# GNN layer on one core: the gathers of source rows are issued without waiting for earlier gathers to land

## The chip, the cores and the metric

One core of a Trainium2 chip (trn2) runs the whole program. The time is the device time of one execution in microseconds; the figure for a kernel is the median of several runs. A traced run also has a span, from its first to its last recorded instruction.

## What is computed

The layer works on 3125 nodes with 128 features and 50,000 edges sorted by destination. Each edge has one of 16 types, each node one of 8.

```python
h = jnp.maximum(_layernorm(x, axis=-1), 0.0)
hW = jnp.einsum('nd,tdf->tnf', h, W_edge) + b_edge[:, None, :]
msg = hW[etypes, src]
seg = dst * T + etypes
counts = segment_sum(ones, seg)
msg = msg / counts[seg][:, None]
agg = segment_sum(msg, dst)
hN = jnp.einsum('nd,tdf->tnf', h, W_node) + b_node[:, None, :]
out = x + relu(hN[ntypes, arange(N)] + agg)
```

## The kernel before

**Data.** `h` is kept as two float16 parts side by side, 256 columns, in SBUF (`hh`) and in device memory (`h_table`). Sums run over raw `h` rows per (destination, edge type); the edge matrices are applied afterwards to the sums. `cnt_table` and `rc_table` hold the counts and their reciprocals.

**Tiles, pairs, blocks.** The edges form 391 tiles of 128. Two tiles are a pair, and there are `PAIRS` = 196. Eight pairs (`PPB`) go with one block of 128 destination nodes, and there are `NB` = 25 blocks. For each tile the source rows of its 128 edges are brought to SBUF: one indirect DMA on POOL's queue, here called a gather, moves 128 rows of 512 bytes from `h_table` into one slot of `G`. `G` has 70 slots, 2 for each of `BODY + LATE` = 35 pairs. Of each block's 16 tiles one (`is_fetched`, the second tile of the block's last pair) isn't gathered: PE multiplies one-hots with `hh` (`pe_fetch`, L276) and ACT copies the result into `G` (`act_fetch`, L283). So there are 368 gathers, 15 a block in the steady part.

**PE.** `sums` (L693) does four matmuls a pair, `G` against a one-hot of (type, destination), into one of four banks `acc`. It waits for the two gathers of the pair, for the one-hots of DVE (L964) and for the bank to be added. Between the pairs stand parts of the block before: `pe_out_node` (L328, L330), `pe_out_edge` (L337, 16 float32 matmuls after the third and 16 after the fourth pair), `pe_fetch` after the fifth to the seventh, `pe_node` (L317).

**DVE.** For each pair it makes the one-hots three pairs ahead (L964) and adds the bank to the ring `S` (`add`, L973). In three pairs of a block it makes the one-hots of the fetched tile (`dve_fetch`, L267, float16). At the end of a block `dve_scale` (L353, float32, 128x2048) multiplies the block's sums in `S` by `rcb`. Once in four blocks L1019 and L1023 wrap the ring.

**SP.** After each `dve_scale`, `sp_load_rc` (L247) loads the reciprocals of the block after the next, spread over all partitions: 1 MB.

**POOL.** After the constants it issues the gathers in the order of the pairs and does nothing else. Six go out ahead of the test on the data. For the rest, the loop waits for two things: from pair 35 on, for the pair that used the slot 35 pairs earlier (`pair_mm`; PE raises it by `BODY` = 32 at the start), and before every gather, number `n`, for the landing of gather `n - NEAR`, with `NEAR` = 3. Each gather raises one of `TURN` = 8 semaphores `landed`, used in turn, by 16; `wait_landed` knows from `n` the value to wait for. PE waits on the same semaphores. `issuing` is raised before each gather and nobody waits for it here.

The instructions stay on their engines and in their order under the change, so the lines quoted are those below.

Of the kernel before, what the change touches and what calls it, by code (L numbers as in the profile page):

```python
# [25 lines left out]
def gnn_layer(nc, x, src, dst, etype, ntype, w_edge, b_edge, w_node, b_node, out):  # L26
# [16 lines left out]
    RING = 4 * P  # L43
    PPB = 8
    LATE = 3
    NEAR = 3
    BODY = 4 * PPB
    ITERS = (PAIRS - LATE) // BODY
    assert PAIRS - LATE - ITERS * BODY == 1 and NB == 4 * ITERS + 1 and R * W <= 512
    AHEAD = 128  # L50
    TURN = 8
    H_SCALE = 4096.0
    MID = NB * P // 2
    assert MID <= 2048
# [18 lines left out]
    with ctx:  # L73
# [6 lines left out]
        def sem(name):  # L80
            return ctx.enter_context(nc.semaphore(name))
# [127 lines left out]
        issuing = sem("issuing")  # L209
        landed = [sem(f"landed{m}") for m in range(TURN)]  # L210
        oh_ready = sem("oh_ready")
# [163 lines left out]
        def slot_of(pair):  # L375
            return (pair + BODY) % (BODY + LATE)

        def is_fetched(pair, a):
            return a == 1 and pair != PAIRS - 1 and pair >= LATE and (pair - LATE) % PPB == PPB - 1

        def gathers_upto(pair, a):

            return 2 * pair + a - sum(is_fetched(p, 1) for p in range(pair))

        def wait_landed(engine, n):

            engine.wait_ge(landed[n % TURN], 16 * (n // TURN + 1))

        def gather(pool, slot, index, done):
            nc.gpsimd.indirect_dma_start(  # L390
                out=G[:, slot, :], out_offset=None, in_=h_table[:, :],
                in_offset=bass.IndirectOffsetOnAxis(ap=index, axis=0)).then_inc(done, 16)
# [67 lines left out]
        @block.gpsimd  # L460
        def _(pool):
            nc.gpsimd.memset(ones[:, :], 1.0)
            nc.gpsimd.memset(zcol[:, :], 0.0)
            nc.gpsimd.memset(id32[:, :], 0.0).then_inc(consts, 1)
            nc.gpsimd.memset(bias[:, :], 0.0).then_inc(consts, 1)
            pool.wait_ge(consts, 1)
            nc.gpsimd.affine_select(out=id32[:, :], in_=id32[:, :], compare_op=ALU.not_equal, fill=1.0,
                                    base=0, pattern=[[-1, P]], channel_multiplier=1).then_inc(consts, 1)
            pool.wait_ge(consts, 3)
            nc.gpsimd.tensor_copy(id16[:, :], id32[:, :]).then_inc(consts, 1)  # L470
            with nc.allow_low_precision(reason="integers up to 2048 are exact in float16"):
                nc.gpsimd.iota(iota[:, :], pattern=[[1, R * P + 1]], base=0, channel_multiplier=0,
                               allow_small_or_imprecise_dtypes=True)
            nc.gpsimd.iota(pair16[:, :], pattern=[[16, PAIRS]], base=0, channel_multiplier=0,
                           allow_small_or_imprecise_dtypes=True).then_inc(consts, 1)
            pool.wait_ge(consts, 5)
            nc.gpsimd.iota(kcol[32:64, :], pattern=[[0, 1]], base=0, channel_multiplier=1,
                           allow_small_or_imprecise_dtypes=True).then_inc(consts, 1)
            pool.wait_ge(consts, 6)
            nc.gpsimd.iota(node_col[:, :], pattern=[[P, NB]], base=-MID, channel_multiplier=1,  # L480
                           allow_small_or_imprecise_dtypes=True)
            nc.gpsimd.memset(S[:, :, :], 0.0).then_inc(zeroed_s, 1)
            nc.gpsimd.memset(bsel[0:64, :], 0.0).then_inc(zeroed_s, 1)

            pool.wait_ge(src_ready, 1)
            pool.wait_ge(h_stored, 16 * 5)
            for j in range(LATE):
                for a in range(2):
                    gather(pool, 2 * (BODY + j) + a, src_t[:, 2 * j + a:2 * j + a + 1],
                           landed[2 * j + a])  # L490
            pool.wait_ge(flag_ready, 1)
            bad = pool.value_load(flag[0:1, 0:1], min_val=0, max_val=FLAG_MAX)
            pool.wait_ge(mask_ready, 1)
            with pool.If(bad < 1):
                for n in range(2 * LATE - NEAR):
                    wait_landed(pool, n)
                for pair in range(LATE, PAIRS):
                    if pair >= LATE + BODY:

                        pool.wait_ge(pair_mm, pair - LATE + 1)  # L500
                    for a in range(2):
                        if not is_fetched(pair, a):
                            n = gathers_upto(pair, a)
                            wait_landed(pool, n - NEAR)
                            pool.sem_inc(issuing, 1)  # L505
                            gather(pool, 2 * slot_of(pair) + a, src_t[:, 2 * pair + a:2 * pair + a + 1], landed[n % TURN])
            with pool.Else():
                for s in range(0, NB, SEG):
                    with pool.Fori(0, min(SEG, NB - s) * NT) as n:
                        pool.wait_ge(g_src, s * NT + n + 1)  # L510
                        pool.sem_inc(issuing, 1)
                        gather(pool, 0, src_s[:, 0:1], g_rows[s // SEG])
                        pool.wait_ge(g_rows[s // SEG], (n + 1) * 16)
# [601 lines left out]
```

## Time and profile before

| | before |
|---|---|
| median of 3 runs | 618.34 us (616.22 to 618.54) |
| the profiled execution | 615.49 us |
| its span | 613.6 us |
| POOL busy | 407.5 us |
| PE busy | 431.4 us |
| DVE busy | 362.1 us |
| ACT busy | 172.6 us |
| mean granted TensorE clock | 0.904 |

A gather's entry on POOL is the time in which its descriptors are made, not that of the transfer. "Idle before" is the time in which the engine did nothing ahead of an instruction, with what ended it; a wait can be put down to the wrong releaser, or to "issue" where no releaser was found.

### The profile page before, as it was taken

To read this page: it belongs to the slowest core of one execution; us is meant where nothing else is said; L and a number is where in the kernel's file an instruction comes from. 1 tells how busy PE (TensorE), PEld (TensorE's weight loads), DVE (VectorE), ACT (ScalarE), POOL (GpSimd) and SP (SyncE) were. 2 spreads that over 40 slices of the span, in tenths; PEclk is the share of its full clock that TensorE was granted. 3 is DMA by queue.
4 is the path that set the end of the run, shared out by engine and by line. 5 is a ranking of instruction groups with operands and counts; after the bars stand their busy time and mean duration, and the time that the engine had idled before them with its cause. 6 is when DMAs were issued, how large, how long until landed. Compare 5 with 4: busy or idle time off the path is not lost.

```text
span 613.6 us, 9756 instructions
## 1 busy us (share of the span) xinstructions
PE 431.4 (70%) x3143; PEld 350.3 (57%) x3143; DVE 362.1 (59%) x913; ACT 172.6 (28%) x402; POOL 407.5 (66%) x384
## 2 busy tenths in 40 slices
PE   0259839975877676876676676766687586687597
PEld 0259628864666464665464565555566465466377
DVE  5966779866546546645545545646555556555543
ACT  2922424423123303213303303213302312312300
POOL 8077784676766666766766765766776677677760
PEclk9999969989978978988988977988987997987989
DMA  5541155333233313223313323223323323323310
GB/s 151 145 114 49 45 144 185 118 110 117 57 115 118 110 61 113 84 95 112 116 55 110 104 69 111 95 84 113 124 57 107 121 57 108 120 60 104 117 49 12
DMA packets 32497, 60.35 MB, mean 98 GB/s; under 512 B 7416, under 2 KB 22836, under 8 KB 29236
## 3 DMA queue, kind: packets, MB, share of 16 engines
q1 hardware_dynamic: 19372, 34.83, 16.8%
q0 software_dynamic: 11776, 24.14, 13.5%
q10 hardware_dynamic: 1296, 0.71, 0.5%
q8 instruction: 28, 0.46, 0.3%
q14 instruction: 25, 0.20, 0.1%
HBM read 56.01 MB, written 3.65 MB: 97 GB/s over the span
## 4 chain that ended last, share of the span: by engine, by line
DMA 59%; PE 15%; issue 15%; POOL 6%; DVE 2%; ACT 1%; SPq 1%; POOLq 0%; DVEq 0%; ACTq 0%
DMA G<-h_table,src_t 58%; POOL G L390 6%; PE out_ps L337 6%; PE acc L693 5%; PE misc L276 2%; DMA xs<-in_x_dram 1%; PE out_ps L328 1%; ACT union_a L543 1%; PE misc L337 1%; SPq L402 1%; PE node_ps L317 1%; POOLq L505 0%; DVE bsel L907 0%; PE misc L328 0%; PE out_ps L330 0%
## 5 line engine op out<-in xcount | busy, mean ns | idle before, releaser
L390 POOL DMA_INDIRECT G<-h_table,src_t x368 | 393.9, 1070 | 188.7 <-DMA G<-h_table,src_t 120.4
L693 PE MATMUL acc<-oh,G 128*128 128x384 f16 (+1 forms) x784 | 147.6, 321 | 145.9 <-issue 92.6
L973 DVE TENSOR_TENSOR S<-S,acc 128x384 f32 x196 | 108.3, 552 | 200.4 <-PE acc L693 200.0
L693 PEld LDWEIGHTS acc<-oh,G 128*128 128x128 f16 x784 | 74.9, 105 | 208.9 <-issue 132.8
L337 PE MATMUL out_ps<-w_all,union_a 128*128 128x128 f32 x768 | 120.7, 324 | 0.0
L337 PEld LDWEIGHTS out_ps<-w_all,union_a 128*128 128x128 f32 x768 | 117.0, 241 | 0.7
L964 DVE TENSOR_SCALAR oh<-iota,seg 128x224 f16<-128x224 f16 (+1 forms) x396 | 101.8, 309 | 10.3 <-issue 10.3
L283 ACT ACTIVATE G<-misc 128x256 f16<-128x256 f32 x24 | 9.2, 383 | 309.7 <-PE misc L276 309.7
L276 PE MATMUL misc<-hh,union_c 128*128 128x256 f16 x600 | 78.1, 275 | 0.0
L276 PEld LDWEIGHTS misc<-hh,union_c 128*128 128x128 f16 x600 | 59.0, 99 | 5.7
L296 ACT ACTIVATE dg<-id,wmask 128x128 f16<-128x128 f16 x200 | 60.7, 385 | 0.0
L309 ACT ACTIVATE S<-zcol 128x2048 f32<-128x2048 f32 x23 | 43.9, 1909 | 59.5 <-DVE union_a L353 59.5
L353 DVE TENSOR_TENSOR union_a<-S,union_b 128x2048 f32<-128x2048 f32 (+1 forms) x25 | 56.1, 2246 | 0.9
L267 DVE TENSOR_TENSOR union_c<-src_r,union_d 128x1024 f16<-128x1024 f16 (+1 forms) x72 | 51.1, 710 | 2.5
L328 PE MATMUL out_ps<-w_all,hN 128*128 128x128 f32 x384 | 48.8, 282 | 0.0
L328 PEld LDWEIGHTS out_ps<-w_all,hN 128*128 128x128 f32 x384 | 46.3, 197 | 0.0
L673 PE MATMUL acc<-union_c 128*16 128x44 f16 x392 | 31.0, 256 | 6.9 <-DVE union_c L931 6.9
L673 PEld LDWEIGHTS acc<-union_c 128*16 128x16 f16 x392 | 30.8, 114 | 7.0 <-DVE union_c L931 7.0
L317 PE MATMUL node_ps<-dg,hh 128*128 128x512 f16 x100 | 26.1, 384 | 0.0
L304 ACT ACTIVATE hN<-node_ps 128x1024 f32<-128x1024 f32 x25 | 25.0, 1000 | 0.0
L641 PE MATMUL acc<-id,union_b 128*128 128x128 f32 x12 | 2.8, 419 | 17.1 <-DVE union_b L837 17.1
L317 PEld LDWEIGHTS node_ps<-dg,hh 128*128 128x128 f16 x100 | 9.9, 99 | 6.8 <-issue 0.6
(97 smaller groups left out, 171.6 us busy)
## 6 DMA issues: line engine op xcount, KB each, us to landing
union_b<-rc_table SPq DMA_DIRECT2D x25, 1024.0 KB, 4.7
G<-h_table,src_t POOLq DMA_INDIRECT x368, 2.5
h_table<-hh SPq DMA_DIRECT2D x5, 320.0 KB, 2.6
src_row<-in_src_dram SPq DMA_DIRECT2D x24, 64.0 KB, 3.0
out_dram<-os SPq DMA_DIRECT2D x24, 64.0 KB
xs<-in_x_dram SPq DMA_DIRECT2D x4, 320.0 KB, 5.4
w_all<-in_L_gnn_W_node_dram SPq DMA_DIRECT2D x1, 512.0 KB
xs<-in_x_dram SPq DMA_DIRECT2D x1, 256.0 KB
```

What stands on the lines that cost most here:

```text
L267: nc.vector.tensor_tensor(fetch[:, first:end, :], src_r16[:, p:p + 1, :].to_broadcast([P, end - first, P]), node_of[:, first:end, :], ALU. ...
L276: last = nc.tensor.matmul(misc[:, 0:2 * D], fetch[:, k, :], hh[:, k, :], start=(k == 0), stop=(k == NB - 1))
L296: last = nc.scalar.activation(dg[:, p, k, :], id16[:, :], ACT.Copy, scale=wmask[:, bass.ds(b, 1), k])
L309: nc.scalar.activation(S[:, :, r * P:(r + 1) * P], zeros3, ACT.Copy).then_inc(zeroed, 1)
L328: nc.tensor.matmul(into[0:rows, 0:D], hN[:, p, k, 0:rows], w_all[:, R + k, :], start=(k == 0), stop=False)
L337: last = nc.tensor.matmul(into[0:rows, 0:D], Sn[:, p, t, 0:rows], w_all[:, t, :], start=False, stop=(t == R - 1))
L353: nc.vector.tensor_tensor(Sn[:, p, :, 0:rows], S[:, :, r * P:r * P + rows], rcb[:, p, :, 0:rows], ALU.mult).then_inc(scaled, 1)
L390: nc.gpsimd.indirect_dma_start(out=G[:, slot, :], out_offset=None, in_=h_table[:, :], in_offset=bass.IndirectOffsetOnAxis(ap=index, axis=0 ...
L673: last = nc.tensor.matmul(bank[0:R, v * WQ:(v + 1) * WQ], tcnt[:, q, :, 4 * v + a], ncnt[:, q, :, 4 * v + a], start=(a == 0), stop=(a == 3))
L693: last = nc.tensor.matmul(window[:, :, 0:w], G[:, 2 * g_slot + a, part * D:(part + 1) * D], oh[:, o, a, 0:R * w].rearrange("p (t n) -> p t ...
L964: last = nc.vector.tensor_scalar(oh[:, o, a, 0:width], iota_w[:, 0:width], cols[:, a:a + 1], None, ALU.is_equal)
L973: nc.vector.tensor_tensor(span, span, acc[bank][:, 0:R * W].rearrange("p (t n) -> p t n", n=W), ALU.add).then_inc(s_add, 1)
```

## The change

POOL no longer waits for the landing of gather `n - 3`, nor for the landings of the first three ahead of the loop. The wait for the slot (`pair_mm`) stays. There are 70 landing semaphores in place of 8, one for each slot count, so two gathers in flight don't share one. `issuing` is raised once for each pair from pair 35 on. PE's waits name the new semaphores and mean the same.

```diff
     LATE = 3
-    NEAR = 3
     BODY = 4 * PPB
...
-    TURN = 8
+    TURN = 2 * (BODY + LATE)
...
             with pool.If(bad < 1):
-                for n in range(2 * LATE - NEAR):
-                    wait_landed(pool, n)
                 for pair in range(LATE, PAIRS):
                     if pair >= LATE + BODY:

                         pool.wait_ge(pair_mm, pair - LATE + 1)
+                        pool.sem_inc(issuing, 1)
                     for a in range(2):
                         if not is_fetched(pair, a):
                             n = gathers_upto(pair, a)
-                            wait_landed(pool, n - NEAR)
-                            pool.sem_inc(issuing, 1)
                             gather(pool, 2 * slot_of(pair) + a, src_t[:, 2 * pair + a:2 * pair + a + 1], landed[n % TURN])
```

## Rows read from the trace of the kernel before

**Rows 1.** The page: span, and each engine's busy time, share and instructions.
```profile
span 613.6 us, 9756 instructions
PE 431.4 (70%) x3143; PEld 350.3 (57%) x3143; DVE 362.1 (59%) x913; ACT 172.6 (28%) x402; POOL 407.5 (66%) x384
```
**Rows 2.** The chain of waits that ended last, shares of the span by engine.
```profile
DMA 59%; PE 15%; issue 15%; POOL 6%; DVE 2%; ACT 1%; SPq 1%; POOLq 0%; DVEq 0%; ACTq 0%
```
**Rows 3.** Groups: line engine op out<-in xcount | busy us, mean ns | idle before, releaser.
```profile
L390 POOL DMA_INDIRECT G<-h_table,src_t x368 | 393.9, 1070 | 188.7 <-DMA G<-h_table,src_t 120.4
L267 DVE TENSOR_TENSOR union_c<-src_r,union_d 128x1024 f16<-128x1024 f16 (+1 forms) x72 | 51.1, 710 | 2.5
```
**Rows 4.** Waits of POOL: who <- releaser: us in total, times, longest us.
```profile
POOL G L390 <- DMA G<-h_table,src_t: 120.4, 211, 2.8
POOL G L390 <- issue: 47.7, 149, 2.5
POOL G L390 <- PE acc L693: 4.3, 6, 2.4
```
**Rows 5.** Timeline, first gathers: start us, us, engine line op [idle before <-releaser].
```profile
34.55 0.94 POOL L390 DMA_INDIRECT G<-h_table,src_t  x1 [0.30 <-DVEq L910]
35.80 0.95 POOL L390 DMA_INDIRECT G<-h_table,src_t  x1 [0.30 <-issue]
...
40.50 1.00 POOL L390 DMA_INDIRECT G<-h_table,src_t  x1 [1.26 <-DMA G<-h_table,src_t]
```
**Rows 6.** Timeline, one block from its scaling to the next.
```profile
143.08 2.29 DVE L353 TENSOR_TENSOR union_a<-S,union_b 128x2048 f32<-128x2048 f32 x1
...
143.82 2.37 POOL L390 DMA_INDIRECT G<-h_table,src_t  x1 [0.48 <-issue]
...
145.40 0.33 SPq L247 DMA_DIRECT2D union_b<-rc_table  x1
...
150.74 0.68 PE L693 MATMUL acc<-oh,G 128*128 128x384 f16 x4 [3.40 <-DMA G<-h_table,src_t]
151.25 3.38 PE L337 MATMUL out_ps<-w_all,union_a 128*128 128x128 f32 x16
151.25 0.94 POOL L390 DMA_INDIRECT G<-h_table,src_t  x1 [2.38 <-DMA G<-h_table,src_t]
...
155.21 1.96 PE L337 MATMUL out_ps<-w_all,union_a 128*128 128x128 f32 x16
...
159.31 0.68 PE L693 MATMUL acc<-oh,G 128*128 128x384 f16 x4 [0.64 <-issue]
...
161.83 0.68 PE L693 MATMUL acc<-oh,G 128*128 128x384 f16 x4 [0.97 <-issue]
...
165.49 2.31 DVE L353 TENSOR_TENSOR union_a<-S,union_b 128x2048 f32<-128x2048 f32 x1
```
**Rows 7.** DMA issues: kernel's transfer, count, KB each, median us to landing.
```profile
union_b<-rc_table SPq DMA_DIRECT2D x25, 1024.0 KB, 4.7
G<-h_table,src_t POOLq DMA_INDIRECT x368, 2.5
```
**Rows 8.** Timeline, scalings of two blocks while gathers lay ready.
```profile
108.88 2.29 DVE L353 TENSOR_TENSOR union_a<-S,union_b 128x2048 f32<-128x2048 f32 x1
122.52 2.29 DVE L353 TENSOR_TENSOR union_a<-S,union_b 128x2048 f32<-128x2048 f32 x1
```
**Rows 9.** Windows: us, busy of PE, PEld, DVE, ACT, POOL, clock, DMA share, GB/s.
```profile
100.00:125.00 25.00, 25.00 (x205) 21.02 (x204) 22.04 (x55) 9.48 (x23) 16.25 (x15) 1.00 0.34 118
```
**Rows 10.** Timeline, a gather that began just ahead of a scaling.
```profile
256.05 0.95 POOL L390 DMA_INDIRECT G<-h_table,src_t  x1 [0.30 <-DMA G<-h_table,src_t]
256.10 2.29 DVE L353 TENSOR_TENSOR union_a<-S,union_b 128x2048 f32<-128x2048 f32 x1
257.59 1.62 POOL L390 DMA_INDIRECT G<-h_table,src_t  x1 [0.60 <-DMA G<-h_table,src_t]
```
**Rows 11.** Timeline, the last gather, 294 after the one at 151.25.
```profile
596.10 0.94 POOL L390 DMA_INDIRECT G<-h_table,src_t  x1 [0.30 <-issue]
```

## The prediction

> **What bounds the kernel now.** I read the chain of waits first. It gives 59% of the span to DMA, nearly all of it gathers [rows 2], though the page shows POOL busy for 407.5 us of 613.6 [rows 1]. So either the transfers or the rate at which POOL hands them over sets the pace. The groups part it: 368 gathers keep POOL for 393.9 us, 1.07 us each, and it sits idle for 188.7 us ahead of them [rows 3]. What is that idle time? The first gathers, which wait for no landing, start 1.25 us apart: 0.94 us of work and 0.30 us in which nothing runs [rows 5]. That 0.30 stands ahead of nearly every gather, whatever releaser is named. It is the floor between two gathers, and the change doesn't touch it: it was there without a wait.
>
> The timeline of one block shows the rest [rows 6]. From 151.25 on, gathers go out every 1.25 us, and PE takes a pair every 2.5 us, with idle time of 0.64 and 0.97 us ahead of its sums: PE follows POOL. Around the end of the block two things hold POOL up. First, the scaling on DVE (L353) starts at 143.08, and the gather that starts at 143.82 takes 2.37 us in place of 0.94. Second, SP issues the 1 MB load of reciprocals at 145.40; that lands after 4.7 us, where a gather takes 2.5 [rows 7]. The gather of 143.82 lands behind it, near 151, and POOL, allowed three in flight, sits idle for 2.38 us until then.
>
> Is PE or DVE near its own limit? Early on gathers lay ready, and two scalings are 122.52 - 108.88 = 13.64 us apart [rows 8], with PE busy without a gap at the full clock of 2.4 GHz [rows 9]. In the steady part 294 gathers go out between 151.25 [rows 6] and 596.10 [rows 11]: 1.513 us each, 22.7 us for a block of 15. PE and DVE need 13.6, POOL alone sets 22.7.
>
> **What the change removes.** The landing waits. 211 waits of 120.4 us are put down to gathers landing [rows 4]; less the floor of 211 x 0.30 = 63.3 that leaves 57.1 us. Two of them run under a scaling that would have held POOL anyway; I put these at 2.8 us, and keep 54.3 us. The rows named "issue" (47.7 - 149 x 0.30 = 3.0) and PE (4.3 - 6 x 0.30 = 2.5) hold two waits of over 2 us, one of them under a scaling; I leave them where they are. If all of it went, the gain would be 57.1 + 3.0 + 2.5 = 62.6, which is the upper end. By block, 54.3 / 24 = 2.3 us: the 2.38 of the block shown [rows 6] less its floor, and small ones.
>
> Removed also are one wait and one increment for a gather on POOL's own queue. I cost them at nothing: the 0.30 us between two gathers is the same with and without them [rows 5, 6].
>
> **What it adds.** The slot wait was there before and is kept. It doesn't bind: POOL may lead by 35 pairs. At 108.88 us, where the scaling of the second block starts [rows 8], the sums of pair 18 are done; POOL, which starts to gather at about 30 us (six gathers and a first wait lie ahead of 40.50 [rows 5]), can have issued at most 79 / 1.25 = 63 gathers, which is pair 32. The lead is 14 pairs at most, and from there PE, at 13.6 us a block against POOL's 20 and more, closes in.
>
> What gets worse is cover. POOL idle for a landing pays nothing while DVE works on two SBUF inputs. Gathers take 393.9 us and would take 368 x 0.94 = 345.9 us at the duration of an undisturbed one [rows 5, 6], so such operations now cost 48.0 us. POOL was idle on landings for 54.3 of about 566 us of gathering, a tenth. If operations fall on gathers as they do now, the cost becomes 48.0 / 0.905 = 53.0, 5.0 us more. The bounds: 0 more, if the scaling starts just behind a gather's start, as at 256.10, where the gather kept its 0.95 us and the next one, at 257.59, took 1.62 [rows 10]; and for the other end see the last rival.
>
> The Trainium skill bears on this: its page "SBUF — State Buffer" (the section on the two sides of the memory) says that the port pair which VectorE and GpSimd share is an exclusive lock, that whichever starts first holds it for its whole instruction, and that the other is blocked. The gather of 143.82 agrees: it ends 0.8 us behind the scaling's end at 145.37. The scaling of 256.10, begun inside a gather, took its usual 2.29 us, so in that direction the trace does not show a block. By the rule a scaling could start up to a gather's length late; with 0.94 us more in PE's cycle, worked out below, the sum would be about 592 in place of 569, and the rule speaks for the first rival.
>
> **What is late next.** The 1 MB load still delays landings, and PE still waits for them at the third pair of a block (150.74, 3.40 us idle). But POOL no longer stops with it: three or four gathers land together, and PE can catch up. Its own cycle, starting with that stall: 150.74 - 143.08 = 7.7 us from scaling to third pair, then 165.49 - 150.74 = 14.75, less its idle 0.64 + 0.97, is 13.1: 20.8 us [rows 6]. POOL's block becomes 22.7 - 2.3 + 0.2 = 20.6. The two are nearly equal, but the stall is only full when PE has no reserve; any lead that POOL gains shortens it. So I take POOL's 20.6.
>
> **The sum.** 613.6 - 54.3 + 5.0 = 564.3 us of span. The end behind the last gather (613.6 - 596.1 = 17.5 us) [rows 1, 11] is unchanged. The profiled execution took 1.9 us more than its span: 566.2. It lies 2.85 us below the median of its three runs, so for the median I say 569.
>
> **The rivals.**
> - PE becomes the bound: the landing stall moves from POOL to PE and is not caught up. For it: the near equality above; and at the lower clock, 1.2 GHz, half an edge product takes 3.38 us, at the upper 1.96 [rows 6]. With both halves low the cycle is 20.8 + 1.4 = 22.2, a gain of only 24 x 0.5 = 12 us. Against it: an engine that is behind works without gaps, and in such a stretch the clock is full [rows 9]. Between the ends, about 24 x 1.3 = 31 us of gain: 587 us, within 569 and 606.
> - More is won: all 62.6 us go and no lock is added: 618 - 63 = 556 us.
> - The waits only change place: with more than three gathers in flight, generation itself waits for the queue to drain, a gather of 143.82 would be followed by ones of 2 to 3 us in place of 0.94, and the time is 618, the same. Nothing in the rows has over three in flight for long; the gathers behind a late landing took 0.94. By the page "Perfetto Trace Analysis" of the Trainium skill (DMA instruction, SWDGE), transfers may begin before generation ends, above all if more descriptors are made than the buffer holds.
> - Slower: without the pause, DVE's two-input operations fall on gathers in full. Place: every block. Price: scaling 2.29, three of L267 at 0.71 [rows 3], in all 4.4 us a block against 48.0 / 24 = 2.0 now: 24 x 2.4 = 58 us, more than the 54.3 gained. With the slowing of single gathers that follow, which I put at up to 0.02 us each (7 us), the time is 618 + 11 = 629. It decides above 2.3 us more of lock a block, or 0.15 us more for each of the 368 gathers. Against it: one phase that the trace shows costs little [rows 10]; all four at their worst in every block is unlikely.
>
> **How the numbers follow.** Forecast (POOL stays the bound, 569) 0.66; PE bound (587) 0.14; more is won (556) 0.07; waits change place 0.05; slower 0.05; 0.03 for a mixture that ends near the old time. The range: down to 553, the case of more gained with 3 us for the spread of runs; up to 597, which takes in most of the PE case. 0.5% (3 us) is about what a measurement can tell here. Faster: 0.66 + 0.14 + 0.07 = 0.87. Same: 0.05 + 0.02 = 0.07. Slower: 0.06.
>
> **What would show it.** On POOL: idle before gathers falls from 188.7 to some 130 us, the floor and the start; busy rises from 393.9 to about 399; the last gather starts near 547 in place of 596.1. Behind the gather caught by a scaling, the third gather comes 1.25 us after the second. PE's wait at the third pair stays or grows, and its next sums follow without gaps. The step on PE is wrong if POOL's gathers wait for `pair_mm`, or gathers lie landed for many us in the late blocks. The step on the queue is wrong if gathers of over 1.2 us stand where no DVE operation with two inputs runs. I am wrong on the cover if the mean gather is above 1.12 us.

## The result and the profile after

| | before | after |
|---|---|---|
| median of 10 runs each | 619.47 us | 561.68 us (558.8 to 565.82) |
| ratio after / before | | 0.906, 95% interval 0.902 to 0.911 |
| the profiled execution | 615.49 us | 562.61 us |
| its span | 613.6 us | 560.8 us |
| granted TensorE clock, mean | 0.904 | 0.865 |

The kernel is 9.4% faster. The clock isn't the cause: two executions of the changed kernel took 559.3 and 559.5 us at a mean granted clock of 0.852 and 0.911. The page of the changed kernel, in the same views as [rows 1, 2, 3]; every line number from the removed lines on is smaller, so L390 of before is L389 here, L353 is L352, L693 is L689, L337 is L336:

```profile
span 560.8 us, 9554 instructions
...
PE 416.1 (74%) x3143; PEld 348.2 (62%) x3143; DVE 363.4 (65%) x913; ACT 172.7 (31%) x402; POOL 414.5 (74%) x384
...
PE 36%; POOL 28%; DMA 17%; issue 11%; DVE 5%; ACT 1%; SPq 1%; DVEq 0%; POOLq 0%; ACTq 0%
...
L389 POOL DMA_INDIRECT G<-h_table,src_t x368 | 401.0, 1090 | 127.9 <-issue 106.1
```

The chain runs through DMA for 17% of the span, where it was 59% before. Most of that is still the landing of gathers: 14% of the span, 58% before. Idle time ahead of the gathers fell from 188.7 us [rows 3] to 127.9, and gathers became slower, 401.0 us in place of 393.9. The waits of POOL, in the columns of [rows 4]:

```profile
POOL G L389 <- issue: 106.1, 348, 0.3
...
POOL G L389 <- PE acc L689: 5.5, 18, 0.3
```

None of these waits is longer than 0.3 us, the floor. One wait for `h_table`, 16.0 us at the start, makes up the rest. The slot wait never binds: what is named PE is 0.3 us too. These 18 names mislead the chain, though. It gives PE 36% of the span, and it gets from POOL to PE mostly by such gaps (at 193.24 and at 257.07, for example), in which POOL waited for nothing. So the share of PE doesn't show that PE is the bound; the experiments below decide that. The timeline of one block, to be read beside [rows 6]:

```profile
173.32 2.29 DVE L352 TENSOR_TENSOR union_a<-S,union_b 128x2048 f32<-128x2048 f32 x1
173.51 2.92 POOL L389 DMA_INDIRECT G<-h_table,src_t  x1 [0.30 <-issue]
...
175.64 0.33 SPq L246 DMA_DIRECT2D union_b<-rc_table  x1
...
176.74 1.13 POOL L389 DMA_INDIRECT G<-h_table,src_t  x1 [0.30 <-issue]
...
178.17 0.95 POOL L389 DMA_INDIRECT G<-h_table,src_t  x1 [0.31 <-issue]
...
179.42 0.95 POOL L389 DMA_INDIRECT G<-h_table,src_t  x1 [0.30 <-issue]
180.67 0.94 POOL L389 DMA_INDIRECT G<-h_table,src_t  x1 [0.30 <-issue]
181.21 1.17 PE L689 MATMUL acc<-oh,G 128*128 128x384 f16 x4 [4.36 <-DMA G<-h_table,src_t]
...
184.96 0.68 PE L689 MATMUL acc<-oh,G 128*128 128x384 f16 x4
...
187.28 0.68 PE L689 MATMUL acc<-oh,G 128*128 128x384 f16 x4
...
188.78 0.68 PE L689 MATMUL acc<-oh,G 128*128 128x384 f16 x4
...
190.16 0.68 PE L689 MATMUL acc<-oh,G 128*128 128x384 f16 x4
```

The scaling catches a gather, which takes 2.92 us. The 1 MB load follows at 175.64. The third gather behind the caught one goes out at 179.42, 1.25 us after its forerunner, where POOL of before stood still for 2.38 us. PE still waits for the late landing, 4.36 us at 181.21; but then its sums start 1.4 to 1.5 us apart at the end of the row, in place of 2.5, and the time is made good before the block ends. The gather of 176.74 takes 1.13 us, not 0.95: a DVE operation held it, as is told further down. The last gather:

```profile
542.31 0.99 POOL L389 DMA_INDIRECT G<-h_table,src_t  x1 [0.30 <-issue]
```

So the span is 60.8 us less idle, 7.1 us more in gathers, and 18.5 us behind the start of the last gather in place of 17.5: -60.8 + 7.1 + 1.0 = -52.7, against 613.6 - 560.8 = 52.8.

### The profile page after: what moved, and what is told of

Its sections match the earlier page's. It is cut to its first block, busy times and chain, and to the rows that moved or that the text cites. A ratio compares the mean times of both kernels' runs of the same rounds, so it can differ in the third digit from the quotient of the medians.

```text
span 560.8 us, 9554 instructions
## 1 busy us (share of the span) xinstructions
PE 416.1 (74%) x3143; PEld 348.2 (62%) x3143; DVE 363.4 (65%) x913; ACT 172.7 (31%) x402; POOL 414.5 (74%) x384
## 3 DMA queue, kind: packets, MB, share of 16 engines
q1 hardware_dynamic: 19372, 34.83, 18.5%
## 4 chain that ended last, share of the span: by engine, by line
PE 36%; POOL 28%; DMA 17%; issue 11%; DVE 5%; ACT 1%; SPq 1%; DVEq 0%; POOLq 0%; ACTq 0%
POOL G L389 28%; DMA G<-h_table,src_t 14%; PE out_ps L336 11%; PE acc L689 9%; PE acc L669 6%; PE misc L275 5%; PE out_ps L327 2%; DMA xs<-in_x_dram 2%; PE node_ps L316 1%; ACT union_a L539 1%; PE misc L336 1%; DMA cnt_table<-union_b 1%; SPq L401 1%; DVE union_b L986 1%; DVE oh L960 1%
## 5 line engine op out<-in xcount | busy, mean ns | idle before, releaser
L389 POOL DMA_INDIRECT G<-h_table,src_t x368 | 401.0, 1090 | 127.9 <-issue 106.1
L689 PE MATMUL acc<-oh,G 128*128 128x384 f16 (+1 forms) x784 | 141.9, 311 | 107.5 <-DMA G<-h_table,src_t 70.7
L969 DVE TENSOR_TENSOR S<-S,acc 128x384 f32 x196 | 108.1, 552 | 147.7 <-PE acc L689 147.1
L689 PEld LDWEIGHTS acc<-oh,G 128*128 128x128 f16 x784 | 75.9, 102 | 157.3 <-DMA G<-h_table,src_t 75.7
L336 PE MATMUL out_ps<-w_all,union_a 128*128 128x128 f32 x768 | 120.0, 323 | 0.4 <-DVE union_a L352 0.4
L336 PEld LDWEIGHTS out_ps<-w_all,union_a 128*128 128x128 f32 x768 | 116.3, 239 | 1.3 <-DVE union_a L352 0.6
L960 DVE TENSOR_SCALAR oh<-iota,seg 128x224 f16<-128x224 f16 (+1 forms) x396 | 104.1, 316 | 9.3 <-issue 9.3
L352 DVE TENSOR_TENSOR union_a<-S,union_b 128x2048 f32<-128x2048 f32 (+1 forms) x25 | 56.1, 2243 | 0.9
L266 DVE TENSOR_TENSOR union_c<-src_r,union_d 128x1024 f16<-128x1024 f16 (+1 forms) x72 | 50.9, 707 | 2.5
L327 PE MATMUL out_ps<-w_all,hN 128*128 128x128 f32 x384 | 47.1, 276 | 0.0
L327 PEld LDWEIGHTS out_ps<-w_all,hN 128*128 128x128 f32 x384 | 44.8, 192 | 0.0
L669 PEld LDWEIGHTS acc<-union_c 128*16 128x16 f16 x392 | 30.8, 114 | 7.0 <-DVE union_c L927 7.0
```

Of the source, the lines that this page charges most:

```text
L266: nc.vector.tensor_tensor(fetch[:, first:end, :], src_r16[:, p:p + 1, :].to_broadcast([P, end - first, P]), node_of[:, first:end, :], ALU. ...
L327: nc.tensor.matmul(into[0:rows, 0:D], hN[:, p, k, 0:rows], w_all[:, R + k, :], start=(k == 0), stop=False)
L336: last = nc.tensor.matmul(into[0:rows, 0:D], Sn[:, p, t, 0:rows], w_all[:, t, :], start=False, stop=(t == R - 1))
L352: nc.vector.tensor_tensor(Sn[:, p, :, 0:rows], S[:, :, r * P:r * P + rows], rcb[:, p, :, 0:rows], ALU.mult).then_inc(scaled, 1)
L389: nc.gpsimd.indirect_dma_start(out=G[:, slot, :], out_offset=None, in_=h_table[:, :], in_offset=bass.IndirectOffsetOnAxis(ap=index, axis=0 ...
L669: last = nc.tensor.matmul(bank[0:R, v * WQ:(v + 1) * WQ], tcnt[:, q, :, 4 * v + a], ncnt[:, q, :, 4 * v + a], start=(a == 0), stop=(a == 3))
```

## The experiments

Ratios are to the kernel before on the same chip; the changed kernel's is 0.906.

**Semaphores alone.** The kernel before with one constant changed.

```diff
-    TURN = 8
+    TURN = 2 * (BODY + LATE)
```

> The kernel before with 70 landing semaphores and the wait for gather n - 3 kept. Theory (the pause behind late landings was the cost): the same time as before, about 618 to 619 us, idle before the gathers still near 188 us. Rival (eight shared semaphores or their bookkeeping cost something): below 610 us.

Measured: 621.06 us, ratio 1.001 (0.998 to 1.004), idle ahead of the gathers 194.1 us. The 70 semaphores alone gain nothing.

**How deep?** The kernel before with `NEAR` = 4, 5 and 7, and 8 semaphores. For 7 the loop's wait stands under `if n >= NEAR`.

```diff
-    NEAR = 3
+    NEAR = 5
```

> The kernel before with four gathers in flight allowed in place of three, 8 semaphores. Theory: the pause behind the 1 MB load is about 2.0 us a block and one gather more is 1.25 us of it, so a pause of about 0.8 us is left: 24 x 1.25 = 30 us of the gain of 58 and the small pauses with it, time 580 to 590 us. Rival (only free issue with separate semaphores gives the gain): 615 us or more.

> The kernel before with five gathers in flight allowed, 8 semaphores. Theory: no pause is left, since two gathers more are 2.5 us: the time of the changed kernel, 560 to 566 us, idle before the gathers near 130 us. Rival (a deep queue is needed): above 575 us.

> The kernel before with seven gathers in flight allowed, 8 semaphores. Theory: the same as with five, 558 to 566 us; what is left of a wait there never ends last.

| gathers in flight | median, us | ratio (95%) | idle ahead of gathers, us |
|---|---|---|---|
| 4 | 577.20 | 0.931 (0.926 to 0.935) | 152.3 |
| 5 | 561.55 | 0.907 (0.902 to 0.912) | 127.9 |
| 7 | 562.78 | 0.907 (0.903 to 0.911) | 127.9 |

Five in flight give the whole gain; the wait for a landing may stay, if it is for an old enough one. With four the time is below the 580 to 590 that I expected. Idle time fell by 36.4 of the 60.8 us that the full change takes away, a little more than the 30 us of my sum; some 30 pauses of 0.05 us and more over the floor are left, 24.9 us in all. The rest is the profiled execution of before, which at 615.49 us was faster than any of the others: the spans differ by 37.7 us, the medians by 44.0. The waits of POOL with five:

```profile
POOL G L390 <- issue: 70.8, 232, 0.4
POOL G L390 <- DMA G<-h_table,src_t: 38.4, 126, 0.3
```

126 waits still bear the name of a landing and are 0.3 us long, 38.4 in all. The name alone says nothing; the excess over the floor does.

**Who makes the landings late?** The load of reciprocals is cut from 1 MB to 64 KB from the third block on, in the kernel before and in the changed one. The scaling then uses old values for 15 of 16 edge types.

```diff
+            if not isinstance(b, int) or b < 2:
+                ...
+            else:
+                sp.dma_start(rcb[:, p, 0, :],
+                             rc_table[bass.ds(b, 1), 0].to_broadcast([P, P])
+                             ).then_inc(rc_in[p], 16)
```

> The kernel before, with the load of reciprocals cut from 1 MB to 64 KB from the third block on (the scaling then uses old values for 15 of 16 edge types). Theory: the late landings that POOL waited for come from this load, so the pauses go though the wait for gather n - 3 is kept: 565 to 575 us, idle before the gathers 130 to 140 us. Rival (landings are late because POOL's own generation is held up by DVE): above 605 us.

> The changed kernel with the same cut of the load. Theory (POOL's issue rate is the bound): landings are prompt, but the time stays within 1% of the changed kernel, 556 to 565 us. Rival (PE, stalled at the third pair of each block, is the bound): 24 times 1 to 2 us less, 515 to 540 us.

Before with the small load: 581.59 us, ratio 0.940 (0.935 to 0.945). Neither theory's range; two thirds of the gain, not all. Its waits:

```profile
POOL G L395 <- DMA G<-h_table,src_t: 77.2, 192, 2.7
POOL G L395 <- issue: 59.5, 170, 3.1
```

Over the floor, the waits named after landings are 77.2 - 192 x 0.30 = 19.6 us, against 57.1 in the kernel before. But those named "issue" grew, from 3.0 to 59.5 - 170 x 0.30 = 8.5 us. Under whatever name, idle time ahead of the gathers fell from 188.7 to 155.4 us. So the 1 MB load made 33.3 of the 60.8 us that the change takes away; what makes the others stays open. (The share of the time won is larger than that of the idle time, since the gathers stayed at 392.2 us busy here, where the full change makes them 7.1 us longer.) Among the "issue" ones three pauses of 2.2 to 2.8 us over the floor stand out, ahead of the gathers number 113, 219 and 325 (counted from 0), each 106 after the last. With four in flight and the full load the same three gathers wait 0.9 to 1.6 us over the floor, with five or more not at all. It isn't so in every run with three in flight: in the kernel before, number 325 doesn't wait, and with 70 semaphores the three wait 0.9, 0 and 0.3 us. They behave as waits for a landing, that of the gather three or four before; why every 106th should land late was not tried.

The changed kernel with the small load: 556.77 us, ratio 0.900 (0.895 to 0.906). Where the landings are prompt, almost nothing more is won: POOL's rate is the bound, not PE's stall. What there is, some 5 us, goes with the gathers themselves (395.0 us busy, 401.0 in the changed kernel).

**DVE operations that hold gathers up.** Two pieces of idle DVE work are put behind each scaling, with two SBUF inputs, and, as the control, with one. Their result is used by nobody.

```diff
+                for k in range(2):
+                    dve.wait_ge(extra, 2 * b + k)
+                    nc.vector.tensor_tensor(scratch[:, :, :], ones[:, :].unsqueeze(1).to_broadcast([P, R // 2, P]),
+                                            id32[:, :].unsqueeze(1).to_broadcast([P, R // 2, P]),
+                                            ALU.add).then_inc(extra, 1)
```

> The changed kernel plus two float32 tensor_tensor on SBUF of 128x1024 behind each scaling, about 2.3 us of DVE a block, on data that nobody uses. Theory (DVE's two-input operations hold up gathers, and POOL is the bound): each costs a gather 0.4 to 1.1 us, 1.2 to 2.2 us a block, 590 to 615 us, POOL busy up by 30 to 50 us. Rival (DVE has slack and nothing shares a path with it): within 1% of the changed kernel.

> The control: the changed kernel plus two tensor_reduce over 128x1024 float32 behind each scaling, one SBUF input, about the same DVE time, on data that nobody uses. Theory: no lock, so within 1% of the changed kernel, 556 to 567 us, gathers' busy time unchanged within 5 us. Rival (any DVE time behind the scaling delays the chain): the same loss as with the two-input operations.

Measured: 560.67 us (ratio 0.906, 0.901 to 0.912) with two inputs, 559.56 us (0.905, 0.899 to 0.910) with one. My theory failed on the first, so the control tells nothing; whether a `tensor_reduce` holds a gather stays open. The timeline shows why it may have been the place and not the operation:

```profile
338.72 2.29 DVE L354 TENSOR_TENSOR union_a<-S,union_b 128x2048 f32<-128x2048 f32 x1
339.58 2.25 POOL L397 DMA_INDIRECT G<-h_table,src_t  x1 [0.30 <-issue]
340.93 2.48 DVE L359 TENSOR_TENSOR scratch<-ones,id 128x1024 f32<-128x1024 f32 x2
...
342.13 0.94 POOL L397 DMA_INDIRECT G<-h_table,src_t  x1 [0.30 <-issue]
```

A gather caught by a scaling (ends 341.01) is let go at its end and takes 0.82 us from there to 341.83. By my reading that leaves 0.94 - 0.82 = 0.12 us at the head of a gather in which it doesn't mind being locked out. The next starts at 342.13, when the first extra operation has 0.01 to 0.02 us to go. The second extra operation begins 0.05 us behind the gather's start, and that is too late to stop it. It is so in all 23 blocks in which gathers still go out. The same two operations were then put where nothing ties them to the gathers, in the fifth and the seventh pair of a block:

```diff
+                        if v in (4, 6):
+                            dve.wait_ge(extra, 8 * i + 2 * g + (v == 6))
+                            nc.vector.tensor_tensor(scratch[:, :, :], ...).then_inc(extra, 1)
```

> The changed kernel plus one float32 tensor_tensor on SBUF of 128x1024, 1.22 us, in each of the fifth and seventh pair of a block, where its place against the gathers is free, on data that nobody uses. Behind the scaling the same two cost nothing, and in that trace every gather behind them asked for the port just as the first one ended. Theory (two SBUF inputs hold up a gather): about 0.6 us each, 1.2 us a block, 580 to 595 us. Rival (inputs that are broadcast, 128 columns read over again, hold nothing up): within 1% of the changed kernel.

Measured: 590.21 us, ratio 0.954 (0.951 to 0.958). The same 58 us of DVE work cost nothing in one place and 28 us in another. Of this run a group and two places of the timeline:

```profile
L391 POOL DMA_INDIRECT G<-h_table,src_t x368 | 427.1, 1161 | 127.7 <-issue 103.3 <-DMA h_table<-hh 15.8 <-PE acc L691 8.2
```
```profile
302.91 1.22 DVE L1028 TENSOR_TENSOR scratch<-ones,id 128x1024 f32<-128x1024 f32 x1
303.56 1.39 POOL L391 DMA_INDIRECT G<-h_table,src_t  x1 [0.30 <-issue]
...
306.24 1.22 DVE L1028 TENSOR_TENSOR scratch<-ones,id 128x1024 f32<-128x1024 f32 x1
306.52 1.76 POOL L391 DMA_INDIRECT G<-h_table,src_t  x1 [0.30 <-issue]
```

Both gathers end 0.82 us behind the DVE operation (304.95 and 308.28, against 304.13 and 307.46), and the gathers are busy for 26 us more. Of these, 18 us are at the 37 gathers that the extra operations held; most of the others are at one-hots and scalings of the kernel itself, which now meet the gathers less luckily.

**One input can do it too.** The theory above speaks of two SBUF inputs. The trace of the changed kernel shows that this is too narrow. L960 makes one-hots with a float16 `tensor_scalar`, which has one tensor input. Two of its instructions and a gather:

```profile
186.82 0.51 DVE L960 TENSOR_SCALAR oh<-iota,seg 128x224 f16<-128x224 f16 x2 [0.49 <-issue]
186.93 0.99 POOL L389 DMA_INDIRECT G<-h_table,src_t  x1 [0.31 <-issue]
```

The first of the two ends at 187.10, and the gather ends 0.82 us behind it, at 187.92. In that trace 12 gathers that began inside an L960 ended so, at 0.95 to 1.03 us. In 23 blocks the gather behind the caught one is held to the end of L261, again a `tensor_scalar` with one input, here from int32 to float16. It follows an L960 without a gap, and the gather takes 1.12 to 1.14 us:

```profile
176.41 0.50 DVE L960 TENSOR_SCALAR oh<-iota,seg 128x224 f16<-128x224 f16 x2
176.83 0.22 DVE L261 TENSOR_SCALAR src_r<-src_row 128x128 f16<-128x128 int32 x1
```

The price is small here, 4.6 us of the gathers' busy time, because these operations are short. Two gathers at the start of the program, of 2.48 and 4.83 us, don't fit the 0.82 us: they end 0.13 us behind a one-input `tensor_scalar` of about 1.8 us (L903, L989) that began inside them. What holds them there stays open.

**Shorter scalings.** If a gather waits only for the one instruction that runs, the same work in pieces costs less.

```diff
-            nc.vector.tensor_tensor(Sn[:, p, :, 0:rows], S[:, :, r * P:r * P + rows], rcb[:, p, :, 0:rows],
-                                    ALU.mult).then_inc(scaled, 1)
+            for t in range(0, R, R // 4):
+                tt = slice(t, t + R // 4)
+                last = nc.vector.tensor_tensor(Sn[:, p, tt, 0:rows], S[:, tt, r * P:r * P + rows],
+                                               rcb[:, p, tt, 0:rows], ALU.mult)
+            last.then_inc(scaled, 1)
```

> The changed kernel with each scaling of 128x2048 done as four of 128x512 of about 0.57 us. In the trace of the changed kernel a gather that starts inside a scaling ends 0.82 us behind the scaling's end (22 of 22), and one that started more than about 0.1 us ahead of it isn't touched. Theory (a gather asks for the port some 0.12 us after its start, waits for the end of the one DVE instruction that then runs, and DVE doesn't wait for it): the mean cost of a scaling to POOL falls from 1.5 us (34.6 us in all) to about 0.6 us, 24 x 0.9 = 22 us less, 535 to 545 us, gathers' busy time from 401 to about 380 us. Rival (the port is held over all four, or the gather's cost has another cause): 556 us or more.

> The same with eight scalings of 128x256. Theory: shorter holds of about 0.3 us, cost to POOL about 0.1 to 0.3 us a block, up to 8 us less than with four, 528 to 545 us; DVE's own time up by some 0.3 us a block, which POOL hides. Rival as for four: 556 us or more.

| scaling in | median, us | ratio (95%) | gathers busy, us |
|---|---|---|---|
| 1 piece (the changed kernel) | 561.68 | 0.906 (0.902 to 0.911) | 401.0 |
| 4 pieces | 540.80 | 0.875 (0.871 to 0.879) | 377.9 |
| 8 pieces | 534.74 | 0.864 (0.861 to 0.866) | 370.2 |

Both fell where expected, and both beat the changed kernel. DVE pays for it, and nobody waits for that: the groups of the gathers and of the scaling with eight pieces, and one block with four:

```profile
L392 POOL DMA_INDIRECT G<-h_table,src_t x368 | 370.2, 1006 | 127.6 <-issue 105.5 <-DMA h_table<-hh 15.7 <-PE acc L692 6.1
...
L354 DVE TENSOR_TENSOR union_a<-S,union_b 128x256 f32<-128x256 f32 (+1 forms) x200 | 68.4, 412 | 0.9
```
```profile
265.96 2.54 DVE L354 TENSOR_TENSOR union_a<-S,union_b 128x512 f32<-128x512 f32 x4
266.29 1.18 POOL L392 DMA_INDIRECT G<-h_table,src_t  x1 [0.30 <-issue]
267.77 0.94 POOL L392 DMA_INDIRECT G<-h_table,src_t  x1 [0.30 <-issue]
...
270.04 0.76 DVE L266 TENSOR_TENSOR union_c<-src_r,union_d 128x1152 f16<-128x1152 f16 x1
...
270.36 1.25 POOL L392 DMA_INDIRECT G<-h_table,src_t  x1 [0.30 <-issue]
```

With eight pieces the scaling takes 68.4 us in place of 56.1 in all. In the block shown the first gather is let go after the first piece (0.24 us lost), and the second, inside the same four, loses nothing.

The totals came out as expected, but in part by luck. Sorted by the operation that ended 0.82 us ahead of the gather's end, the scalings cost POOL 34.0 us in the changed kernel, 4.0 with four pieces and 4.4 with eight. So four pieces did away with far more than the 22 us that I expected, and eight pieces with nothing further. What partly hid it was L266, the one-hots of the fetched tile. It cost 6.8 us in the changed kernel, 14.8 with four pieces (one such gather, of 270.36, is above) and 7.3 with eight. The step from four to eight pieces came from there, and not from shorter holds.

**Fewer rows a gather.** From pair 35 on, gathers fetch 64 rows in place of 128, so half of the edges read old rows.

```diff
-                out=G[:, slot, :], out_offset=None, in_=h_table[:, :],
+                out=G[0:rows, slot, :], out_offset=None, in_=h_table[:, :],
```

> The changed kernel with 64 rows a gather in place of 128 from pair 35 on (half of the edges of those pairs read old rows). Theory (POOL's time for making descriptors is the bound and goes with the rows): a gather takes 0.5 to 0.6 us, POOL's block falls under that of PE and DVE (13.6 us where gathers lay ready, up to 16 with the late landing), 430 to 480 us. Rival 1 (a gather's cost is fixed): 545 us or more. Rival 2 (PE with its stall is already the bound at 20.8 us a block): 545 us or more with short gathers.

Measured: 551.53 us, ratio 0.890 (0.887 to 0.893).

```profile
L389 POOL DMA_INDIRECT G<-h_table,src_t x368 | 391.8, 1065 | 127.8 <-issue 102.1 <-DMA h_table<-hh 15.9 <-PE acc L690 9.4
```

My theory had the bound right and the price wrong. The median gather takes 0.91 us with 64 rows and 0.95 in the changed kernel: half the rows save 4% of it. A gather's cost on POOL is nearly fixed between these two sizes. So this run can't tell how far PE and DVE could go; the eight pieces can in part, since PE kept pace at 534.74.

**All of them together.** Idle time ahead of the gathers is 127.6 to 127.9 us in each of these runs. If POOL is the bound, the span must follow the busy time of the gathers. It does, while the share of the chain that is named PE wanders:

| the changed kernel with | gathers busy, us | change | span, us | change | PE in the chain |
|---|---|---|---|---|---|
| nothing else | 401.0 | | 560.8 | | 36% |
| the small load | 395.0 | -6.0 | 553.7 | -7.1 | 24% |
| extra operations in free places | 427.1 | +26.1 | 585.7 | +24.9 | 50% |
| 64 rows a gather | 391.8 | -9.2 | 551.8 | -9.0 | 54% |
| four pieces | 377.9 | -23.1 | 537.6 | -23.2 | 43% |
| eight pieces | 370.2 | -30.8 | 528.7 | -32.1 | 35% |

## Why the prediction was right

The measured 561.68 us lies within 553 to 597 and 7 below the forecast of 569. Point by point:

- **The landing wait held POOL up.** Right. It was argued from [rows 3 to 6]; that five in flight give all of the gain and 70 semaphores none shows it.
- **The 1 MB load makes landings late.** Right for most of the long pauses, and only for 33.3 of the 60.8 us.
- **The size of what goes, 54.3 us.** Too small: 60.8. I had left the pauses named "issue" and PE in place and taken two off that run under a scaling. Nearly all of it went. The upper end, 62.6, was the better reading: what counts is the excess over the floor of 0.30 us, under whatever name.
- **The floor of 0.30 us.** Right, and unchanged without any wait.
- **The cover, 5.0 us more in gathers.** 7.1 measured, mean gather 1.09 us, within the 1.12 that I named. The size was partly luck, since a tenth more of everything is not what came. Gathers held by scalings cost 34.0 us in place of 32.4. The two-input one-hots (L267, now L266) held 21 gathers in place of 9 and cost 6.8 us in place of 3.1. About 1 us is the undisturbed gather, 0.947 us in place of 0.944. The sum was also misread: of the 48.0 us that I put down to operations with two SBUF inputs, 4.7 stand behind L262 and L964, which have one. The last rival's extreme, 58 us, was far off; its mechanism is real: extra operations put in by hand cost 28 us.
- **The end.** 1.0 us longer, where I had no change.
- **PE catches up.** Right. Its stall at the third pair grew from 3.40 us (at 150.74) to 4.36 (at 181.21), over the blocks from 126 us on from 3.9 to 4.4 on average, and prompt landings bring only some 5 us more. The rival "PE becomes the bound" is out, as is "the waits change place": 42 gathers are longer than 1.2 us, and a DVE operation with two SBUF inputs overlaps every one of them.
- **From span to median.** By the spans the forecast was 564.3 and the measurement 560.8. These 3.5 us are small because errors cancel: 6.5 us too little idle time taken off, against 2.1 more in the gathers and 1.0 at the end. I then added 2.85 us, by which the profiled execution lay below the median of before; after, the profiled execution lies 0.9 us above its median. The difference is 3.8 of the 7 us.
- **The rule of the port.** The Trainium skill, "SBUF — State Buffer", in its section on the two sides of the memory, has an exclusive lock that whoever starts first holds for the whole instruction. The trace agrees in one direction: all 23 gathers of the changed kernel that started inside a scaling ended 0.82 us behind it. In the other direction it differs. Of the changed kernel's scalings 15 began inside a gather, as the one of 256.10 did before [rows 10], and they took 2.29 to 2.31 us; the other full ones took 2.29. Of the 48 extra operations in free places 42 began inside a gather, and they took 1.21 to 1.22 us; the other six took 1.22 to 1.26. The measurement decides, and the rule gave no support to the rival for which I cited it.

## What to carry to other kernels

Where one engine issues transfers and waits for old ones to land, allow as many in flight as go out before the latest landing. Count real starts, since what delays a landing can delay the next starts too: landings came up to 7.6 us after the gather's start here, which is six periods of 1.25 us, and five in flight were enough. In the trace of the changed kernel, which has the landing of 268 gathers, 37 came after the third gather behind had started, 7 after the fourth, and 1 (by 0.2 us) after the fifth. When the issuing engine is the bound, look next at what other engines do to its instructions, not only at its waits: cutting a long two-input VectorE operation into pieces was worth another 27 us here, though it made that operation itself slower. Such a change shifts which operations meet which gathers, so look at each of them afterwards, and not at the total alone. And subtract the floor between two instructions before adding up waits by name.

## What the runs showed of the hardware

- A gather of 128 rows of 512 bytes costs POOL 0.94 us and 0.30 us of gap; one of 64 rows 0.91 us. Between these two the number of rows hardly matters.
- A gather that begins while a VectorE operation with two SBUF inputs runs, with more than 0.12 us of it to go, is held until that operation's end; 0.82 us follow. In the changed kernel this held for float32 (scaling, 23 of 23) and for float16 (L266, 21 of 21). An operation that begins behind the gather's start is too late: 15 scalings did, the nearest 0.01 us behind, and none made its gather longer (the two gathers at the start of the program, told of above, are the exception). A gather that began 0.02 us behind the start of a scaling (at 0.94 us, in the kernel before) also got through.
- The add with one input in PSUM (L969) doesn't hold it: 79 gathers began within one with more than 0.12 us to go, and their mean is 0.95 us. Neither does a float32 `reciprocal` of 128x400 (2 gathers). A `tensor_scalar` with one input to float16 (L960, L261) does, if the gather began at least 0.09 us behind its start and more than 0.12 us ahead of its end. What parts these cases was not tried.
- Operations behind a scaling can fall into step with the gathers that it released: the same two cost 0 us there and 28 us elsewhere.
- With three or four gathers in flight, POOL can pause ahead of gathers number 113, 219 and 325, each 106 after the last (up to 2.8 us over the floor, and about 1.25 us less with four); not every run with three shows all of them. It goes with five. Why a landing is late there stays open.
